# Embedding rows gathered into two buffers, and the first chunk's copies on ScalarE's queue

### What is the reference?

```python
e = stack([tbl_f[ids[:, f]] for f in range(39)], axis=1)       # 512 x 39 x 16
h = x = e
for i in range(3):
    out = relu(einsum('bfd,bgd,fgs->bsd', x, h, W[i]) + b[i])  # s = 128
    h, direct = (out[:, :64], out[:, 64:]) if i < 2 else (None, out)
    outs.append(direct)
z = sum(concat(outs, axis=1), axis=-1)                         # 512 x 256
h = maximum(concat([z, dense_ctx], axis=1) @ W_top1 + b_top1, 0)
h = maximum(h @ W_top2 + b_top2, 0)
y = h @ W_top3
```

### What was edited?

The gathered rows and their indices get two buffers, one for each parity of the chunk; GpSimd waits only for the writes of the chunk two before, and not at all for chunks 0 and 1. The rows are written in four parts instead of three, with a semaphore each. For chunk 0 ScalarE's queue copies each part's fields as soon as that part is written, copies the few further rows after the first part, loads x_same and places it; only then it issues the weights of layer 2 and those of the tower. SyncE waits for the copies of chunk 0 and goes on with the tiles. For later chunks SyncE copies and loads as before. The loop of GpSimd is written out for two chunks.

```diff
-GATHERED = [(0, 5), (5, GATHERS - 1), (GATHERS - 1, GATHERS)]
+GATHERED = [(0, 4), (4, 7), (7, GATHERS - 1), (GATHERS - 1, GATHERS)]
...
-        rows_now = sb("rows_now", [128, GATHERS], I32)
-        gathered_x = sb("gathered_x", [128, GATHERS, DIM])
+        rows_now = sb("rows_now", [128, 2, GATHERS], I32)
+        gathered_x = sb("gathered_x", [128, 2, GATHERS, DIM])
...
+        def repeated(n, f0, f1):
+
+            first, more = x_scratch[n, f0:f0 + 1, :], x_scratch[n, FIELDS + f0:FIELDS + f0 + 1, :]
+            src = bass.AP(first.tensor, first.offset, [[COLS, f1 - f0], [0, ROWS_COPIED], [1, COLS]])
+            dst = bass.AP(more.tensor, more.offset,
+                          [[COLS, f1 - f0], [FIELDS * COLS, ROWS_COPIED], [1, COLS]])
+            return dst, src
+
+        def rest(n):
+            whole = FIELDS * (1 + ROWS_COPIED)
+            return x_scratch[n, whole:X_ROWS, :], x_scratch[n, 0:X_ROWS - whole, :]
+
+        def same_block(n, k):
+            row = SAME_AT[k]
+            return x_same_in[FIELDS * k:FIELDS * (k + 1), :], x_scratch[n, row:row + FIELDS, :]
...
             c0, c1 = Chunk(0), Chunk(1)
             write_scratch(c0)
-            copy_scratch(c0)
-            load_same(c0)
+
+            sp.wait_ge(first_copied, 16 * (len(GATHERED) + 1))
             load_doubles(c0)
...
             def find_rows(c):
-
-                nc.gpsimd.tensor_tensor(rows_now[:, :], ids_sb[:, bass.ds(c * GATHERS, GATHERS)],
+                if not (isinstance(c.n, int) and c.n < 2):
+
+                    for p in range(len(GATHERED)):
+                        pool.wait_ge(scratch_written[p], c.n * 16 - 16)
+                nc.gpsimd.tensor_tensor(rows_now[:, c.parity, :], ids_sb[:, bass.ds(c.n * GATHERS, GATHERS)],
                                         bases_sb[:, :], ALU.add)
...
             pool.wait_ge(ids_loaded, 32)
-            find_rows(0)
-            for g in range(GATHERS):
-                gather(g)
-
-            pool.wait_ge(scratch_written, WRITES)
-            find_rows(1)
-            for g in range(GATHERS):
-                gather(g)
...
+            for c in (Chunk(0), Chunk(1)):
+                find_rows(c)
+                for g in range(GATHERS):
+                    gather(c, g)
...
-            for n, w in ((1, w1), (2, w2)):
-                act.dma_start(w_raw[n][:, :, :], w).then_inc(w_loaded[n], 16)
+            act.dma_start(w_raw[1][:, :, :], w1).then_inc(w_loaded[1], 16)
+            for p, (g0, g1) in enumerate(GATHERED):
+                act.wait_ge(scratch_written[p], 16)
+                act.dma_start(*repeated(0, PER * g0, min(PER * g1, FIELDS))).then_inc(first_copied, 16)
+                if p == 0:
+                    act.dma_start(*rest(0)).then_inc(first_copied, 16)
+            act.wait_ge(first_copied, 16 * (len(GATHERED) + 1))
+            for k in range(SHIFTS):
+                act.dma_start(*same_block(0, k)).then_inc(x_same_loaded, 16)
+            place_same(0)
+            act.dma_start(w_raw[2][:, :, :], w2).then_inc(w_loaded[2], 16)
             act.dma_start(wt1_sb[:, :, :], wt1[0:256, :].rearrange("(t p) n -> p t n", p=128)).then_inc(top_loaded, 16)
...
             act.dma_start(dense_sb[:, :], dense).then_inc(top_loaded, 16)
-            place_same(0)
             finish0(0)
```

More of the change, by code:

```diff
@@ L144, in build @@
     with ctx:
-        WRITES = 16 * len(GATHERED)
         COPIES = 16 * 2
         x_scratch = nc.dram_tensor("x_scratch", [CHUNKS, X_ROWS, COLS], F32, kind="Internal")
-        ids_sb = sb("ids_sb", [128, CHUNKS * GATHERS], I32)
+        ids_sb = sb("ids_sb", [128, (CHUNKS + 1) * GATHERS], I32)
         bases_sb = sb("bases_sb", [128, GATHERS], I32)
-        rows_now = sb("rows_now", [128, GATHERS], I32)
-        gathered_x = sb("gathered_x", [128, GATHERS, DIM])
+        rows_now = sb("rows_now", [128, 2, GATHERS], I32)
+        gathered_x = sb("gathered_x", [128, 2, GATHERS, DIM])
         w_raw = {0: sb("w0_raw", [PAIR_ROWS, TILES0, SIZE]), 1: sb("w1_raw", [128, TILES, SIZE]),
@@ L197, in build @@
         x_gathered = [sem(f"x_gathered{p}") for p in range(len(GATHERED))]
-        scratch_written = sem("scratch_written")
+        scratch_written = [sem(f"scratch_written{p}") for p in range(len(GATHERED))]
         x_same_loaded = sem("x_same_loaded")
@@ L201, in build @@
         scratch_copied = sem("scratch_copied")
+        first_copied = sem("first_copied")
         doubles_loaded = [sem(f"doubles_loaded{p}") for p in range(len(PARTS0))]
@@ L243, in write_scratch @@
                             "(g f) (r d) -> (f r) g d", f=PER, d=DIM)
-                        sp.dma_start(x_c, gathered_x[:, g0:g1, :]).then_inc(scratch_written, 16)
+                        sp.dma_start(x_c, gathered_x[:, c.parity, g0:g1, :]).then_inc(scratch_written[p], 16)
                     else:
                         x_c = x_scratch[c.n, PER * g0:FIELDS, :].rearrange("f (r d) -> (f r) d", d=DIM)
-                        sp.dma_start(x_c, gathered_x[0:LAST, g0, :]).then_inc(scratch_written, 16)
+                        sp.dma_start(x_c, gathered_x[0:LAST, c.parity, g0, :]).then_inc(scratch_written[p], 16)
             def copy_scratch(c):
[L251 to L260, removed]
+                for p in range(len(GATHERED)):
+                    sp.wait_ge(scratch_written[p], c.n * 16 + 16)
+                sp.dma_start(*repeated(c.n, 0, FIELDS)).then_inc(scratch_copied, 16)
+                sp.dma_start(*rest(c.n)).then_inc(scratch_copied, 16)
+                sp.wait_ge(scratch_copied, c.n * COPIES)
             def load_tiles(c, at, shift, n, done):
@@ L267, in load_same @@
             def load_same(c):
[L268 to L271, removed]
+                for k in range(SHIFTS):
+                    sp.dma_start(*same_block(c.n, k)).then_inc(x_same_loaded, 16)
             def load_doubles(c):
@@ L284, in load_singles @@
                         load_tiles(c, at, shift, n, singles_loaded[p])
-            sp.dma_start(ids_sb[:, :], ids).then_inc(ids_loaded, 16)
+            sp.dma_start(ids_sb[:, 0:CHUNKS * GATHERS], ids).then_inc(ids_loaded, 16)
             sp.dma_start(bases_sb[:, :], bases).then_inc(ids_loaded, 16)
@@ L327, in find_rows, with gather, iteration @@
             def find_rows(c):
-                nc.gpsimd.tensor_tensor(rows_now[:, :], ids_sb[:, bass.ds(c * GATHERS, GATHERS)],
+                if not (isinstance(c.n, int) and c.n < 2):
+                    for p in range(len(GATHERED)):
+                        pool.wait_ge(scratch_written[p], c.n * 16 - 16)
+                nc.gpsimd.tensor_tensor(rows_now[:, c.parity, :], ids_sb[:, bass.ds(c.n * GATHERS, GATHERS)],
                                         bases_sb[:, :], ALU.add)
                 pool.drain()
-            def gather(g):
+            def gather(c, g):
                 n = 128 if g < GATHERS - 1 else LAST
                 nc.gpsimd.indirect_dma_start(
-                    gathered_x[0:n, g, :], None, table,
-                    bass.IndirectOffsetOnAxis(ap=rows_now[0:n, g:g + 1], axis=0)).then_inc(x_gathered[gathered_in(g)], 16)
+                    gathered_x[0:n, c.parity, g, :], None, table,
+                    bass.IndirectOffsetOnAxis(ap=rows_now[0:n, c.parity, g:g + 1], axis=0))\
+                    .then_inc(x_gathered[gathered_in(g)], 16)
             pool.wait_ge(ids_loaded, 32)
-            find_rows(0)
-            for g in range(GATHERS):
-                gather(g)
-            pool.wait_ge(scratch_written, WRITES)
-            find_rows(1)
-            for g in range(GATHERS):
-                gather(g)
-            with pool.Fori(0, CHUNKS - 2) as i:
+            for c in (Chunk(0), Chunk(1)):
+                find_rows(c)
+                for g in range(GATHERS):
+                    gather(c, g)
+            def iteration(c):
                 done = 0
@@ L355, in _ @@
                         if not done:
-                            pool.wait_ge(scratch_written, i * WRITES + 2 * WRITES)
-                            find_rows(i + 2)
+                            find_rows(c.after(2))
                         for n in range(done, done + GATHERS_AT[g]):
-                            gather(n)
+                            gather(c.after(2), n)
                         done += GATHERS_AT[g]
+            with pool.Fori(0, CHUNKS - 2, 2) as i:
+                iteration(Chunk(i, 0))
+                iteration(Chunk(i + 1, 1))
         @block.vector
```

### What did one profiled run look like?

The page is one execution under the profiler, slowest core; times in us unless marked ns, Lnnn a source line. Parts: engine busy times, 40 slices in busy tenths (PEclk is TensorE's granted clock), DMA queues, the critical chain, the costliest instruction groups (busy, mean ns, idle before and its releaser), DMA issues.

```text
span 716.0 us, 5917 instructions
## 1 busy us (share of the span) xinstructions
PE 676.5 (94%) x1592; PEld 300.8 (42%) x1592; DVE 462.4 (65%) x419; ACT 91.0 (13%) x141; POOL 155.3 (22%) x180
## 2 busy tenths in 40 slices
PE   0189999999999999999999999999999999999998
PEld 0034444444444444444444444444444444444345
DVE  1176849496685849597685849587685849584510
ACT  0012111020201111020201111020201111020201
POOL 5523322305050311305050411305050220000000
PEclk9999999999999999999999999999999999999997
DMA  7574626355462616454451716455451636340000
GB/s 257 166 227 159 180 88 210 120 180 150 149 181 75 213 43 205 125 180 150 164 166 72 226 32 200 130 180 150 158 172 54 182 95 206 120 176 0 1 1 0
DMA packets 76806, 99.17 MB, mean 139 GB/s; under 512 B 28117, under 2 KB 31317, under 8 KB 76544
## 3 DMA queue, kind: packets, MB, share of 16 engines
q1 hardware_dynamic: 69378, 93.30, 39.9%
q10 hardware_dynamic: 2302, 4.52, 1.8%
q0 software_dynamic: 5120, 1.29, 1.7%
HBM read 97.80 MB, written 5.47 MB: 144 GB/s over the span
## 4 chain that ended last, share of the span: by engine, by line
PE 94%; DMA 2%; POOL 1%; issue 1%; DVE 0%; ACT 0%; SPq 0%; POOLq 0%; DVEq 0%
PE acc L547 91%; PE top_acc L588 1%; POOL gathered_x L337 1%; DMA gathered_x<-table_dram,rows_now 1%; PE top_acc L565 1%; DMA x_tiles<-x_scratch 1%; PE top_acc L568 1%; PE top_acc L564 1%; DMA x_scratch<-x_scratch 0%; DVE z L392 0%; PE acc L593 0%; ACT x_tiles L483 0%; DMA x_scratch<-gathered_x 0%; SPq L270 0%; SPq L256 0%
## 5 line engine op out<-in xcount | busy, mean ns | idle before, releaser
L547 PE MATMUL acc<-z,w_raw 128*128 128x512 f32 (+1 forms) x1504 | 649.2, 594 | 35.9 <-DVE z L392 35.9
L392 DVE TENSOR_TENSOR z<-x_tiles,h 128x1024 f32<-128x1024 f32 x320 | 372.8, 1214 | 165.4 <-ACT h L450 115.9
L547 PEld LDWEIGHTS acc<-z,w_raw 128*128 128x128 f32 (+1 forms) x1504 | 286.7, 191 | 397.6 <-issue 386.0
L337 POOL DMA_INDIRECT gathered_x<-table_dram,rows_now x160 | 151.7, 948 | 68.9 <-issue 68.9
L392 DVE TENSOR_TENSOR z<-x_tiles,x_same 117x1024 f32<-117x1024 f32 x64 | 69.1, 1087 | 58.5 <-DMA x_tiles<-x_scratch 25.9
L450 ACT ACTIVATE h<-acc,bias 64x512 f32<-64x512 f32 x64 | 41.7, 651 | 309.2 <-PE acc L547 308.4
L329 POOL TENSOR_TENSOR rows_now<-ids_sb,bases_sb 128x10 int32<-128x10 int32 x16 | 3.3, 208 | 354.1 <-DMA x_scratch<-gathered_x 351.5
L447 ACT ACTIVATE x_same<-x_same_in 117x512 f32<-117x512 f32 x16 | 9.6, 602 | 189.1 <-DMA x_same_in<-x_scratch 178.2
L450 ACT ACTIVATE direct<-acc,bias 64x512 f32<-64x512 f32 x32 | 21.8, 683 | 59.0 <-DVE pooled L399 58.6
L405 DVE TENSOR_REDUCE pooled<-direct 128x512 f32 (+1 forms) x16 | 10.9, 679 | 13.2 <-ACT direct L475 13.2
L475 ACT ACTIVATE direct<-acc,bias 128x512 f32<-128x512 f32 x16 | 11.0, 688 | 30.6 <-PE acc L547 30.3
(11 more groups left out here) (24 smaller groups left out, 14.2 us busy)
## 6 DMA issues: line engine op xcount, KB each, us to landing
x_tiles<-x_scratch SPq DMA_DIRECT2D x64, 512.0 KB, 5.0
x_tiles<-x_scratch SPq DMA_DIRECT2D x32, 1024.0 KB, 5.4
x_tiles<-x_scratch SPq DMA_DIRECT2D x16, 768.0 KB, 7.7
x_tiles<-x_scratch SPq DMA_DIRECT2D x32, 128.0 KB, 6.7
x_scratch<-x_scratch SPq DMA_DIRECT2D x16, 234.0 KB
x_same_in<-x_scratch SPq DMA_DIRECT2D x48, 78.0 KB
gathered_x<-table_dram,rows_now POOLq DMA_INDIRECT x160, 4.2
w_raw<-w_dram ACTq DMA_DIRECT2D x2, 1280.0 KB, 9.7
```

The lines of the kernel that those rows point to most:

```text
L337: nc.gpsimd.indirect_dma_start(gathered_x[0:n, g, :], None, table, bass.IndirectOffsetOnAxis(ap=rows_now[0:n, g:g + 1], axis=0)).then_inc( ...
L392: nc.vector.tensor_tensor(z[0:k, s, 0:n, :], in0, h.unsqueeze(1).broadcast_to([k, n, COLS]), ALU.mult).then_inc(z_ready, 1)
L547: final = nc.tensor.matmul(acc[layer][:, :], w_raw[layer][:, t, :], z[0:k, s, t - j, :], start=(first and t == j), stop=(last and t == j + ...
```

### How fast was the old version?

| | |
|---|---|
| time, three runs | 717.45, 717.63, 719.44 us; median 717.63 |
| profiled execution | 717.79 us, span 716.0 us |
| TensorE busy | 676.5 us, 94% of the span |
| VectorE, ScalarE, GpSimd busy | 65%, 13%, 22% |
| first matmul starts | 33.25 us |
| DMA from 10 to 15 us | 398 GB/s, engines 97% busy |
| DMA from 20 to 24 us | 12 GB/s, engines 12% busy |
| DMA from 30 to 33 us | 390 GB/s, engines fully busy |

### What was expected?

The prediction took TensorE's unbroken 624.02 us of matmuls as the bound, leaving only the 43.68 us start to move: 717.6 - 2.6 + 0.2 = 715.2 us, range 713.6 to 717.7.

### Faster or slower?

About level: a run takes 0.49% more time than it did.

The changed kernel took 722.29 us against 718.24 us of the kernel before (medians of 18 runs each): ratio 1.0049, interval 1.0038 to 1.0060, so about 4 us slower. The profiled execution's span is 719.3 us, against 716.0 us.

The account below looks back on a forecast made before the run.

Parts of the forecast that it names:

- the unbroken 624 us of matmuls: From 43.68 us TensorE is fed without gap for 624.02 us, so the loops over chunks 1 to 15 cannot gain.
- the start's gain: In the 43.68 us before chunk 0's main pass: 2.6 us saved, passed on through tile load, products and prologue matmuls.
- a price of 0.2 to 1 us: Chunk 0's start: late layer 2 weights take bandwidth from the third part of the tiles, charged 0.2 to 1 us.
- its way to a slower time: Late weights and tiles halve each other or ScalarE stalls; TensorE enters the loop 2.5 us later, about 720 us; slower 0.10.
- layer 2's weights landed by about 38 us: Start: layer 2's 1280 KB, begun near 29 us, land at 37 to 39, before TensorE's wait near 38 to 41.
- The 1.8 us of slack at TensorE: Chunk 0's start: products of the tiles' third part had about 1.8 us of slack at TensorE, limiting the charge.
- 2.6 us saved by the copies and x_same: Chunk 0's start: copying by parts saves 1.3 us, moving x_same off SyncE's queue 1.25 us; together 2.6 us.
- less 0.2: Chunk 0's start: the amount added back in the sum against the 2.6 us saved, from the 0.2 to 1 us charge.
- still arrive earlier than the tiles: Chunk 0's start: x_same loads on ScalarE's queue run beside the tiles and land before them, removing 1.25 us from SyncE.

### Why was the prediction wrong?

**The main cause.** The changed kernel took 722.29 us instead of 718.24 because TensorE stood idle for 3.72 us in its main loop, between layer 1 of chunk 0 (the first 32 rows of the batch) and layer 0 of chunk 1, waiting for x_same of chunk 1, the operand by which VectorE multiplies the tiles for layer 0. The change moved about 2.4 MB of weights (layer 2 and the tower) into the time in which chunk 0's tiles, its windows of embedding rows, are loaded. They share the DMA engines, so chunk 1's writes, which stand in SyncE's queue behind those tiles, landed late, and the copy that waits for them was issued 26.4 us after the tiles instead of 19.1. That used up the 5 us by which the tiles were issued sooner and 2.3 us more: chunk 1's copy went from 46.50 to 48.82 us, and its x_same, placed at 59.95 us before, at 62.77. TensorE, which had entered the main loop 1.80 us sooner, stood idle and then worked for 8 us at granted clocks of 0.73 and 0.84 instead of 1.00; from the entry to the tower it took 630.00 us instead of 624.02. With the changed kernel's tower weights, 1.1 MB of the 2.4, moved further back, behind chunk 0's pass, the 26.4 us became 23.6, the gap vanished, and the kernel took 715.71 us, 0.33% less than before. With x_same of chunk 1 loaded ahead of chunk 1's tiles in the changed kernel, and nothing else, the idle time shrank to 0.56 us and it took 716.93 us, 0.35% less than before.

**The step that failed.** The prediction read the unbroken 624 us of matmuls as saying that the loops cannot gain and that only the start can move, and carried the start's gain to the end. A matmul chain without gaps shows that its supplies came in time, not with how much to spare. The first deadline behind the entry, x_same of chunk 1, had 0.7 us at most: it was placed at 59.95 us and its first product was ready at 61.87, and TensorE was through with the layer before at about 62.54. In the changed kernel TensorE was through at 61.01, so by estimate a gap of about 0.9 us would have opened even with that supply unmoved; the late weights made it 3.72.

**Where the late weights were looked for.** The prediction gave them a price of 0.2 to 1 us, for the third part of chunk 0's tiles, and its way to a slower time had TensorE enter the loop late. Neither happened in the changed kernel: layer 2's weights landed by about 38 us, as forecast, VectorE did not wait for that part, and the entry was early. The weights cost the next thing in SyncE's queue. The 1.8 us of slack at TensorE that the prediction gave the products of the third part was also read too large: in the kernel before, the first of them was ready at 37.35 us, and TensorE came to it at 38.28. A late entry does happen, though by those tiles and not by the weights' own landing: with the weights late and the rest as before, they were issued 1.6 us behind the tiles, VectorE waited 6.34 us for the third part, TensorE entered at 48.40 us, and the kernel took 721.65 us.

**The start itself.** The prediction counted 2.6 us saved by the copies and x_same, less 0.2; the entry came 1.80 us sooner. The 2.6 itself came out: from the issue of chunk 0's last write to that of its tiles it took 3.79 us instead of 6.40. But the tiles were issued 5.0 us sooner, since the last gather landed sooner too, its write issued at 18.62 us instead of 21.00, with the DMA engines 40% busy from 10 to 15 us instead of 97%. The late weights do that: moved alone, they brought that write to 18.29 us, and with them in front again it was issued at 21.35. That term was missing. And x_same did not "still arrive earlier than the tiles": on ScalarE's queue beside them it was placed 6.4 us after its issue instead of 3.1, and VectorE's first product waited for it, 7.0 us after the tiles' issue instead of 4.5. The prologue's matmuls took 8.41 us instead of 7.78: 5.0 - 2.55 - 0.63 = 1.8. That this sum lies near the forecast is luck, since terms that it did not have cancel.

The Trainium skill, DMA: Bandwidth & Descriptors, section "Issuing engines are not separate DMA queues", says that DMAs of all issuing engines run on the same 16 DMA engines and interleave, so that another issuer saves only issue time. The trace agrees twice: x_same took 6.4 us instead of 3.1 beside the tiles, and SyncE's queue took 26.4 us instead of 19.1 beside ScalarE's weights.

**What the parts do alone.** The two buffers and the four parts, with all weights early and SyncE copying, took 718.78 us, the same as before; they made x_same of chunk 1 1.6 us later, which the old start hid but for about 0.3 us. The copies on ScalarE's queue with all weights early took 720.58 us: the first written part then landed at 21.67 us, all copies followed it, x_same came 6.4 us after its issue, and the main loop was entered at 46.58 us, 2.9 us later than before. So in these runs copying by parts saved nothing with the weights in front of it, and the moved weights did harm where they met tiles that were wanted soon, chunk 0's when moved alone and chunk 1's supplies in the changed kernel.

### What carries over to other kernels?

A chain in which one engine never stops says nothing on the slack of what feeds it: before a start is moved forward, compare, for the next supplies behind it, when each was ready and when it was wanted. Bytes that are moved out of one crowded stretch of DMA land in another, and what pays may be the next transfer in a queue, several steps away; what is needed last (here the tower's weights) should go behind all that the pipeline's filling needs. Another issuing queue gave no bandwidth here (x_same took 6.4 us beside the tiles and 3.1 ahead of them): a small load on the critical path belongs ahead of the large ones, not beside them.

### What did the runs show of the hardware that was not expected?

- A write of 6 KB to the scratch took 1.41 us from issue to landing on quiet DMA engines and 6.69 us behind the tile loads in its queue and beside ScalarE's weights (at 42.04 us of the changed kernel). The Trainium skill, DMA: Bandwidth & Descriptors, section "Queues, rings and completion order", says that each DMA engine consumes a ring's descriptors in order, which agrees with that.
- SyncE itself was held while it issued the three larger writes of chunk 1 (32, 24 and 16 KB): 4.11, 4.77 and 2.97 us in the changed kernel's chain, where each of the two larger writes of chunk 1 took 0.38 us in the kernel before, issued 6 us later and with SyncE waiting for gathers between them.
- The last gather landed 4.95 us after its issue with the weights' traffic ahead of it, and 2.26 us after it with the weights of layer 2 and the tower moved back alone.
- An idle time of 3.72 us was followed by 8 us at granted clocks of 0.73 and 0.84, which cost about 2.0 us more: the gap cost 5.7 us in all, 1.5 times its length.
